# A fused attention and MLP layer on one core: bias added in two halves, a 16-bit sum of sizes, and new orders for front, steady loop and tail

## The chip, the core and the metric

One NeuronCore of a Trainium2 chip runs the whole program. PE is the matmul engine, DVE, ACT and POOL (GpSimd) are the vector, scalar and general engines, SP issues transfers. The metric is device time in microseconds, the median of the runs.

## What is computed

4 x 1024 tokens of width 512 pass one transformer layer, in float32:

```
q = x @ Wq (16 heads of 32); k = x @ Wk; v = x @ Wv (one head of 32, shared by all)
rotary embedding on the first 16 of 32 dimensions of q and k
attn = softmax(q k^T / sqrt(32) + mask), mask: 0 <= i - j < 128
x = layernorm(x + (attn @ v) @ Wo + bo)
gate = silu((x @ e4m3(gate_w)) * gate_scale); up = (x @ e4m3(up_w)) * up_scale
x = layernorm(x + ((gate * up) @ e4m3(down_w)) * down_scale)      # inner width 1536
```

The three MLP weights are rounded to 8-bit floats; the kernel does this rounding itself.

## The kernel before

The tokens are cut into 16 groups of 256, two tiles of 128 each. For precision most matmuls are made of a high and a low part. Everything stays on the chip but x, the output and a detour of q through DRAM that rearranges it by heads.

The work of a group is cut into steps, each of which belongs to one engine and often has namesakes on others that continue it. In the lists a step reads name.arguments:group. Each engine runs its own list in exactly that order and waits on semaphores for what it needs, so the lists set everything. FIRST is an explicit list up to the point at which three groups are under way; there the number behind the colon is the group. ORDER is one iteration of the steady loop, in which the number is an age: in iteration n, step s:a works on group n - a. Before the change iterations n = 3 to 18 all use ORDER, and a step whose group does not exist (16 and more) is left out. So the tail, n = 16 to 18, is the plain list with holes.

The steps that matter here:

- XT: PE transposes x, ACT and DVE split it into high and low. Q, KV: PE projects. KE (ACT) and KX (PE) turn k and v back into rows; KV on DVE, five small operations, adds the halves and rotates k; KV on ACT takes absolute values of v and sums them up; KH (ACT, DVE) splits k; KT (PE, ACT) transposes it into `k_stack`. VB on DVE makes the power-of-two scale of v out of the sum of sizes, which a matmul against a column of ones' kind spreads over the partitions; VH, VL split v.
- Q on DVE turns q (two operations for Q.0), QA on POOL adds the two parts, QH.0 (ACT, POOL) splits them; QH.1 (ACT) and Q.1 (DVE) split the unrotated half; QP and QS on SP park q in DRAM and load it back by heads.
- S.a.r: scores of tile a, four heads r (PE), merged and masked by ACT and DVE, with the row maximum; E: exponentials (ACT); R, N: reciprocal (DVE) and normalising (POOL). PT: transposing the probabilities (PE), splitting them (ACT, DVE); PM on DVE masks a second copy of them. PV, PW: probabilities times v. O2 (ACT), O3 (DVE): split that output; WO (PE): output projection.
- XB on POOL adds the bias `bo` to the residual x, which LR on SP has loaded into `x1`, for both tiles in one operation. LN1 (DVE) adds WO's result; LNS, LN2: layernorm; X1T: transpose.
- G.i, U.i: gate and up, block i of 12 (PE); A1, A2, B: silu, product, high and low part of it (ACT, DVE, POOL); DN.i: down projection (PE). Y, YA, YS, YN: second residual and layernorm (DVE, POOL); ST stores.
- Only in FIRST: C.k loads a chunk of MLP weights; W (ACT, POOL), WE, WA (DVE) round it to 8 bits, in 36 chunks. SW splits the attention weights, SW.4 that of `Wo`. IN makes constants out of loaded ones. Z and SC are PE's fill-in and scale transposes.

The sum of sizes is part of KT before: PE waits for `v_summed` and `k_split`, makes one matmul of `v_sum` (float32) against `v_weigh` (float32, 2 columns), and then two transposes. LN1 of either tile waits for the one signal of XB.

## Time and profile before

| | us |
|---|---|
| runs: median (range) of 3 | 1031.13 (1030.66 to 1618.9) |
| profiled execution | 1030.49 |
| span of its trace | 1028.7 |
| PE / DVE / ACT / POOL busy | 958.0 / 824.3 / 627.4 / 447.9 |
| mean granted clock of PE | 0.969 |

The span runs from the first to the last instruction in the trace. Busy times of PE are those of pipelined matmuls, so a high share does not mean that it runs at its peak. In timelines a bracket tells how long the engine was idle before an instruction and which instruction of which engine released it. The granted clock is a share of full speed: 1.00 is 2.4 GHz and 0.50 is 1.2 GHz.

### The profile page before, as it was taken

The page shows a single profiled execution, that of the slowest core. Times are in us where ns is not written, and L with a number is a line of the kernel's source. Part 1 is how long each engine was busy: PE and PEld are TensorE (multiplying, and loading weights), DVE is VectorE, ACT ScalarE, POOL GpSimd, SP SyncE. Part 2 cuts the span into 40 slices and gives each one's busy share as a digit, 9 for nine tenths or more (in the row PEclk, how much of TensorE's full clock was granted, in tenths as well). Part 3 has the DMA queues.
Part 4 walks back from the last instruction along what each step waited for, and adds up shares of the span by engine and source line. Part 5 has one row for each costly group of instructions (what it writes and reads, how often), then busy time and mean ns, then how long its engine had stood idle before and what let it go on. Part 6 is the DMA issues. An engine that isn't in the chain of part 4 may idle for free.

```text
span 1028.7 us, 21214 instructions
## 1 busy us (share of the span) xinstructions
PE 958.0 (93%) x7305; PEld 793.8 (77%) x7305; DVE 824.3 (80%) x1704; ACT 627.4 (61%) x1937; POOL 447.9 (44%) x576
## 2 busy tenths in 40 slices
PE   4367889999999999999999999999999999999896
PEld 3255667978888887978888887978888887978585
DVE  3798899879797878869797878969797878969664
ACT  3473766657576666657576666657576666757421
POOL 1244365354535354354535344354535344354422
PEclk9578999999999999999999999999999999999899
DMA  7937424160604225160604325160604325150000
GB/s 194 243 108 191 119 73 120 43 161 26 161 18 133 70 79 124 43 161 26 161 19 127 76 74 129 42 162 27 157 21 124 80 69 135 42 124 33 11 22 20
DMA packets 80154, 96.35 MB, mean 94 GB/s; under 512 B 9240, under 2 KB 60848, under 8 KB 75952
## 3 DMA queue, kind: packets, MB, share of 16 engines
q1 hardware_dynamic: 78464, 93.83, 34.0%
q8 instruction: 58, 0.95, 0.4%
q10 hardware_dynamic: 1584, 1.18, 0.4%
q14 instruction: 48, 0.39, 0.1%
HBM read 69.82 MB, written 25.17 MB: 92 GB/s over the span
## 4 chain that ended last, share of the span: by engine, by line
PE 86%; DVE 7%; issue 2%; ACT 2%; POOL 1%; DMA 1%; ACTq 0%; DVEq 0%; POOLq 0%
PE down L747 17%; PE gu L733 16%; PE gu L734 15%; PE pair L658 6%; PE turned L671 5%; PE turned L699 4%; PE turned L569 3%; PE pair L633 3%; PE pair L634 3%; PE turned L571 3%; PE pair L635 3%; PE turned L570 3%; PE turned L719 1%; PE turned L589 1%; DVE grid L890 1%
## 5 line engine op out<-in xcount | busy, mean ns | idle before, releaser
L827 ACT ACTIVATE prob<-prob,top 128x128 f32<-128x128 f32 x512 | 198.0, 391 | 23.3 <-DVE top L982 23.3
L1132 POOL TENSOR_TENSOR hid_lo<-mlp_tmp,hid_hi 128x256 fp32r<-128x256 f32 x192 | 141.4, 740 | 156.4 <-ACT hid_hi L860 156.2
L1123 POOL TENSOR_TENSOR prob<-prob,recip 128x512 f32<-128x512 f32 x128 | 139.9, 1099 | 127.3 <-DVE recip L987 127.0
L733 PE MATMUL gu<-x1t_hi,gate_q 128*128 128x256 f16 x768 | 180.5, 275 | 4.9 <-DVE mlp_tmp L1047 2.7
L733 PE MATMUL gu<-x1t_hi,up_q 128*128 128x256 f16 x768 | 179.9, 275 | 0.0
L734 PE MATMUL gu<-x1t_lo,gate_q 128*128 128x256 f16 x768 | 179.6, 274 | 0.0
L734 PE MATMUL gu<-x1t_lo,up_q 128*128 128x256 f16 x768 | 179.5, 274 | 0.0
L747 PE MATMUL down<-down_q,hid_hi 128*128 128x512 f32 x384 | 157.4, 410 | 0.0
L747 PE MATMUL down<-down_q,hid_lo 128*128 128x512 f32 x384 | 151.2, 394 | 0.0
L854 ACT ACTIVATE mlp_tmp<-gu,half_g 128x256 f32<-128x256 f32 x192 | 89.5, 467 | 60.4 <-PE gu L734 60.4
L834 ACT ACTIVATE pt<-turned 128x512 f16<-128x512 f32 x128 | 76.3, 596 | 79.0 <-PE turned L671 79.0
L860 ACT ACTIVATE hid_hi<-mlp_tmp 128x256 fp32r<-128x256 f32 x192 | 79.4, 413 | 71.8 <-DVE mlp_tmp L1047 62.4
L992 DVE SCALAR_TENSOR_TENSOR pt<-turned,pt 128x512 f16<-128x512 f32 x128 | 87.8, 686 | 28.7 <-ACT pt L834 26.9
L658 PE MATMUL pair<-k_stack,q_stack 128*128 128x256 f32 x512 | 94.2, 308 | 11.8 <-DVE prob L979 10.8
L733 PEld LDWEIGHTS gu<-x1t_hi,gate_q 128*128 128x128 bf16 x768 | 75.3, 98 | 35.2 <-issue 23.4
L821 ACT ACTIVATE prob<-pair,pos 128x512 f32<-128x512 f32 x128 | 87.4, 683 | 21.6 <-PE pair L658 19.0
L979 DVE COPY_PREDICATED prob<-seen_q,pair 128x512 f32<-128x512 uint8 x128 | 93.3, 729 | 8.2 <-ACT prob L821 7.6
L827 ACT ACTIVATION_READ_ACCUMULATOR prob<-prob,top 128x1 f32 x512 | 97.4, 190 | 0.0
L1041 DVE SCALAR_TENSOR_TENSOR mlp_tmp<-mlp_tmp,gu 128x256 f32<-128x256 f32 x192 | 79.0, 412 | 19.4 <-ACT mlp_tmp L854 19.3
L658 PEld LDWEIGHTS pair<-k_stack,q_stack 128*128 128x128 f32 x512 | 73.0, 197 | 27.8 <-DVE prob L979 14.6
L999 DVE TENSOR_TENSOR ptc<-pt,seen_h 128x1024 f16<-128x1024 f16 x128 | 92.7, 725 | 0.0
L1047 DVE SCALAR_TENSOR_TENSOR mlp_tmp<-gu,half_gu,mlp_tmp 128x256 f32<-128x256 f32 x192 | 91.4, 476 | 0.8
(119 smaller groups left out, 2161.1 us busy)
## 6 DMA issues: line engine op xcount, KB each, us to landing
q_stack<-q_bounce SPq DMA_DIRECT2D x64, 512.0 KB, 8.1
q_bounce<-q_parts SPq DMA_DIRECT2D x64, 256.0 KB, 2.8
xin<-in_L_attn_x SPq DMA_DIRECT2D x16, 512.0 KB, 11.1
x<-in_L_attn_x SPq DMA_DIRECT2D x16, 512.0 KB, 3.7
out<-x SPq DMA_DIRECT2D x16, 512.0 KB, 2.8
turn<-const_ident SPq DMA_DIRECT2D x16, 384.0 KB, 11.8
stage<-in_L_ffn_gate_w SPq DMA_DIRECT2D x12, 256.0 KB, 4.9
stage<-in_L_ffn_up_w SPq DMA_DIRECT2D x12, 256.0 KB, 3.7
```

The costliest lines, as they stand in the source:

```text
L658: last = nc.tensor.matmul(pair[:, n // 2, (n % 2) * 2 * P:(n % 2 + 1) * 2 * P], q_stack[:, a, HQ * r + n, :], keys, start=True, stop=True)
L733: nc.tensor.matmul(gu[:, i % 2, u, :], w[:, i, c, :], x1t_hi[:, c, :], start=(c == 0), stop=False)
L734: last = nc.tensor.matmul(gu[:, i % 2, u, :], w[:, i, c, :], x1t_lo[:, c, :], start=False, stop=(c == DC - 1))
L747: last = nc.tensor.matmul(down[:, a, :], part[:, i % HID, a * P:(a + 1) * P], down_q[:, i, :], start=(i == 0 and n == 0), stop=(i == IC - ...
L827: last = nc.scalar.activation(prob_of[a][:, h, :], prob_of[a][:, h, :], ACT.Exp, bias=top[:, h:h + 1], accum_out=total_of[a][:, h:h + 1])
L854: nc.scalar.activation(tanh_t[:, i % 2, :], gu[:, i % 2, 0, :], ACT.Tanh, scale=half_g[:, i:i + 1]).then_inc(tanh_done[0], 1)
L979: nc.vector.copy_predicated(p4, seen_q[:].unsqueeze(1).broadcast_to([P, HQ, P]), scores[:, :, 1, :]).then_inc(s_merged[0], 1)
L992: nc.vector.scalar_tensor_tensor(out=pt[:, r, 1, :, :].rearrange("p h n -> p (h n)"), in0=bank_c, scalar=P_SCALE, in1=pt[:, r, 0, :, :].re ...
L999: nc.vector.tensor_tensor(ptc[:, r, :, :, :].rearrange("p u h n -> p (u h) n"), pt[:, r, :, :, :].rearrange("p u h n -> p (u h) n"), seen_ ...
L1047: nc.vector.scalar_tensor_tensor(out=hid_t[:, i % 2, :], in0=gu[:, i % 2, 1, :], scalar=half_gu[:, i:i + 1], in1=silu_t[:, i % 2, :], op0= ...
L1123: nc.gpsimd.tensor_tensor(p4, p4, recip_of[a][:, HQ * r:HQ * r + HQ].unsqueeze(2) .broadcast_to([P, HQ, P]), ALU.mult).then_inc(normalised ...
L1132: nc.gpsimd.tensor_tensor(hid_lo[:, i % HID, :], hid_t[:, i % 2, :], hid_hi[:, i % HID, :].bitcast(F32), ALU.subtract).then_inc(hid_split[ ...
```

## The change

- XB becomes two steps, XB.0 and XB.1, of one tile each; `xb_done` counts two per group, and LN1 of tile a waits for its own half.
- The sum of sizes: ACT copies `v_sum` into a 16-bit `v_size` after it has been summed up; `v_weigh` is 16-bit; the matmul becomes a step KB of its own on PE, with its own signal `size_full` for VB. KT keeps the two transposes.
- FIRST and ORDER are new lists of the same steps (with KB and the two XB). A2.9:0 leaves DVE's FIRST and VB:2 joins it.
- LAST is an explicit list of the last four iterations, n = 15 to 18; the loop with ORDER runs n = 3 to 14.

The diff, cut:

```diff
     "tensor": """
-        XT.0:0 XT.1:0 Q.0:0 Q.1:0 KV:0 SC:0 KX:0 KT:0 S.0.0:0 Z.6:0 S.0.1:0 S.0.2:0 PT.0.0:0 S.0.3:0 S.1.0:0 XT.0:1
-        S.1.1:0 PT.0.1:0 XT.1:1 S.1.2:0 Z.2:0 PT.0.2:0 S.1.3:0 PT.0.3:0 KV:1 Q.0:1 KX:1 PV.0:0 PW.0:0 Z.1:0 WO.0:0
...
+        XT.0:0 XT.1:0 KV:0 Z.6:0 Q.0:0 Q.1:0 KX:0 Z.2:0 SC:0 KB:0 KT:0 S.0.0:0 S.0.1:0 S.0.2:0 PT.0.0:0 S.0.3:0
...
-        SW.0:0 XT.0:0 SW.1:0 SW.2:0 XT.1:0 W.0:0 SW.3:0 QH.0:0 QH.1:0 KE:0 W.1:0 W.2:0 W.3:0 W.4:0 SW.4:0 W.5:0 W.6:0
...
+        SW.0:0 XT.0:0 SW.1:0 SW.2:0 XT.1:0 SW.3:0 W.0:0 KE:0 W.1:0 QH.0:0 W.2:0 QH.1:0 SW.4:0 W.3:0 KV:0 KH:0 KT:0
...
-        XT.0:0 SW.0:0 SW.1:0 XT.1:0 SW.2:0 WE.0:0 SW.3:0 WA.0:0 Q.0:0 IN:0 WE.1:0 Q.1:0 WA.1:0 WE.2:0 WA.2:0 SW.4:0
-        WE.3:0 WE.4:0 KV:0 WA.3:0 WA.4:0 WE.5:0 KH:0 VB:0 WA.5:0 WE.6:0 WE.7:0 WA.6:0 S.0.0:0 WA.7:0 S.0.1:0 R.0.0:0
-        S.0.2:0 WE.8:0 WE.9:0 PT.0.0:0 S.0.3:0 WA.8:0 WE.10:0 WA.9:0 WE.11:0 S.1.0:0 R.0.1:0 XT.0:1 PM.0.0:0 S.1.1:0
-        R.0.2:0 WA.10:0 R.0.3:0 PT.0.1:0 XT.1:1 PM.0.1:0 WE.12:0 S.1.2:0 PT.0.2:0 WA.11:0 WA.12:0 S.1.3:0 PM.0.2:0
...
+        XT.0:0 SW.0:0 XT.1:0 SW.1:0 SW.2:0 WE.0:0 SW.3:0 WE.1:0 WA.0:0 Q.0:0 WE.2:0 Q.1:0 WE.3:0 KV:0 KH:0 WA.1:0 IN:0
+        VB:0 WA.2:0 WE.4:0 WA.3:0 WE.5:0 SW.4:0 WA.4:0 WE.6:0 WE.7:0 WA.5:0 S.0.0:0 S.0.1:0 R.0.0:0 WA.6:0 S.0.2:0
+        R.0.1:0 WA.7:0 PT.0.0:0 S.0.3:0 PM.0.0:0 PT.0.1:0 S.1.0:0 WE.8:0 WE.9:0 PM.0.1:0 S.1.1:0 WE.10:0 WA.8:0
+        R.0.2:0 VL:0 XT.0:1 R.0.3:0 S.1.2:0 WE.11:0 XT.1:1 WA.9:0 WA.10:0 R.1.0:0 PT.0.2:0 S.1.3:0 PT.0.3:0 PM.0.2:0
...
-        C.0:0 C.1:0 C.4:0 C.2:0 C.3:0 C.7:0 L.3:0 QP.0:0 C.5:0 QP.1:0 C.6:0 LD:0 QS:0 C.8:0 C.9:0 C.11:0 C.10:0 LD:1
...
+        C.0:0 C.1:0 C.3:0 C.5:0 C.2:0 C.7:0 C.6:0 L.3:0 QP.0:0 QP.1:0 C.4:0 QS:0 C.9:0 C.10:0 C.8:0 LD:1 C.11:0 C.12:0
...
 ORDER = {
     "tensor": """
-        U.7:3 WO.0:2 G.8:3 PT.1.0:2 DN.4:3 U.8:3 PT.1.1:2 G.9:3 U.9:3 PT.1.2:2 DN.5:3 DN.6:3 PT.1.3:2 G.10:3 U.10:3
-        PV.1:2 KT:1 PW.1:2 S.0.0:1 G.11:3 WO.1:2 S.0.1:1 U.11:3 X1T.0:2 DN.7:3 S.0.2:1 DN.8:3 DN.9:3 X1T.1:2 S.0.3:1
-        DN.10:3 DN.11:3 G.0:2 U.0:2 S.1.0:1 PT.0.0:1 XT.0:0 G.1:2 U.1:2 G.2:2 U.2:2 S.1.1:1 DN.0:2 PT.0.1:1 G.3:2
-        U.3:2 XT.1:0 G.4:2 U.4:2 S.1.2:1 DN.1:2 G.5:2 U.5:2 DN.2:2 PT.0.2:1 KV:0 S.1.3:1 G.6:2 KX:0 U.6:2 PT.0.3:1
-        Q.0:0 DN.3:2 Q.1:0 PV.0:1 PW.0:1 G.7:2
+        U.7:3 WO.0:2 G.8:3 KB:1 KT:1 PT.1.0:2 DN.4:3 U.8:3 PT.1.1:2 DN.5:3 G.9:3 PT.1.2:2 DN.6:3 U.9:3 PT.1.3:2 G.10:3
+        U.10:3 PV.1:2 PW.1:2 S.0.0:1 G.11:3 WO.1:2 S.0.1:1 U.11:3 DN.7:3 X1T.0:2 DN.8:3 S.0.2:1 DN.9:3 X1T.1:2 DN.10:3
+        S.0.3:1 DN.11:3 G.0:2 U.0:2 PT.0.0:1 XT.0:0 S.1.0:1 G.1:2 U.1:2 G.2:2 U.2:2 DN.0:2 G.3:2 U.3:2 S.1.1:1 G.4:2
+        U.4:2 PT.0.1:1 XT.1:0 DN.1:2 G.5:2 S.1.2:1 U.5:2 DN.2:2 PT.0.2:1 KV:0 S.1.3:1 G.6:2 U.6:2 PT.0.3:1 Q.0:0 KX:0
+        Q.1:0 PV.0:1 DN.3:2 PW.0:1 G.7:2
...
-        PT.0.2:1 A1.5:2 KE:0 S.1.3:1 E.1.1:1 PT.0.3:1 E.1.2:1 QH.0:0 A1.6:2 O2.0:1 QH.1:0 B.5:2 B.6:2 A1.7:2 E.1.3:1
...
+        PT.0.2:1 B.3:2 S.1.3:1 KE:0 B.4:2 VH:1 E.1.2:1 A1.6:2 PT.0.3:1 KV:0 KH:0 QH.1:0 QH.0:0 O2.0:1 E.1.3:1 A1.7:2
...
-        S.1.2:1 PT.0.2:1 PM.0.0:1 S.1.3:1 A1.5:2 VL:1 PM.0.1:1 PT.0.3:1 PM.0.2:1 Q.0:0 PM.0.3:1 A2.5:2 KV:0 R.1.0:1
-        O3.0:1 Q.1:0 R.1.1:1 A1.6:2 A2.6:2 LN1.0:1 A1.7:2 LNS.0:1 R.1.2:1 PT.1.0:1 A2.7:2 PM.1.0:1 KH:0 PT.1.1:1
...
+        A2.4:2 S.1.2:1 YN.1:3 PT.0.2:1 S.1.3:1 PM.0.0:1 VL:1 PM.0.1:1 PM.0.2:1 PT.0.3:1 PM.0.3:1 KV:0 Q.0:0 A1.5:2
+        R.1.1:1 A1.6:2 A2.5:2 Q.1:0 R.1.2:1 O3.0:1 A2.6:2 KH:0 LN1.0:1 A1.7:2 LNS.0:1 PT.1.0:1 A2.7:2 PM.1.0:1
...
-        B.4:2 QA:0 QH:0 XB:1 B.5:2 N.1.0:1 N.1.1:1 B.6:2 N.1.2:1 LNS.0:1 B.7:2 N.1.3:1 B.8:2 B.9:2 LNS.1:1 B.10:2
-        B.11:2 N.0.0:0 KV:0 N.0.1:0 N.0.2:0 B.0:1 B.1:1 YS.0:2 B.2:1 YS.1:2 N.0.3:0 B.3:1
+        B.3:2 N.1.0:1 B.4:2 QA:0 KV:0 QH:0 XB.0:1 XB.1:1 B.5:2 N.1.1:1 LNS.0:1 B.6:2 N.1.2:1 N.1.3:1 B.7:2 B.8:2 B.9:2
+        LNS.1:1 B.10:2 B.11:2 N.0.0:0 B.0:1 N.0.1:0 YS.0:2 N.0.2:0 B.1:1 B.2:1 YS.1:2 N.0.3:0
     """,
     "sync": """
         QP.0:1 QP.1:1 QS:1 LD:0 ST:3 LR:1
+    """,
+}
...
+LAST = {
+    "tensor": """
...
+        G.2:14 S.1.1:15 U.2:14 G.3:14 U.3:14 DN.0:14 PT.0.2:15 G.4:14 U.4:14 DN.1:14 S.1.2:15 G.5:14 DN.2:14 U.5:14
+        DN.3:14 PT.0.3:15 S.1.3:15 G.6:14 U.6:14 PV.0:15 PW.0:15 G.7:14 U.7:14 WO.0:15 G.8:14 PT.1.0:15 U.8:14 DN.4:14
...
+    "gpsimd": """
+        B.3:13 B.4:13 QA:15 XB.0:14 XB.1:14 QH:15 N.1.0:14 N.1.1:14 B.5:13 N.1.2:14 KV:15 B.6:13 N.1.3:14 B.7:13
+        LNS.0:14 B.8:13 B.9:13 B.10:13 LNS.1:14 N.0.0:15 B.11:13 N.0.1:15 B.0:14 B.1:14 N.0.2:15 YS.0:13 YS.1:13
+        B.2:14 N.0.3:15 B.3:14 N.1.0:15 B.4:14 XB.0:15 XB.1:15 B.5:14 N.1.1:15 N.1.2:15 B.6:14 B.7:14 N.1.3:15
+        LNS.0:15 B.8:14 B.9:14 LNS.1:15 B.10:14 B.11:14 B.0:15 B.1:15 B.2:15 B.3:15 B.4:15 B.5:15 B.6:15 YS.0:14
+        B.7:15 B.8:15 B.9:15 YS.1:14 B.10:15 B.11:15 YS.0:15 YS.1:15
...
-        v_sum, v_weigh, v_floor = sb("v_sum", [P, 1]), sb("v_weigh", [P, 2]), sb("v_floor", [P, 2])
+        v_sum, v_weigh, v_floor = sb("v_sum", [P, 1]), sb("v_weigh", [P, 2], BF16), sb("v_floor", [P, 2])
+        v_size = sb("v_size", [P, 1], BF16)
         v_bits, v_bound, v_scale = sb("v_bits", [P, 2], I32), sb("v_bound", [P, 2, 2]), sb("v_scale", [P, 1])
         prob_of = [sb(f"prob{a}", [P, H, P]) for a in range(TILES)]
         top = sb("top", [P, H])
@@ -336,14 +400,14 @@
 
         xt_hi_done = signal("xt_hi_done", 2)
         xt_split = signal("xt_split", 2)
-        xb_done = signal("xb_done")
+        xb_done = signal("xb_done", 2)
         v_hi_done = signal("v_hi_done")
         k_hi_done = signal("k_hi_done")
         k_rotated = signal("k_rotated")
         kv_read = signal("kv_read")
         k_split = signal("k_split")
         v_split = signal("v_split")
-        v_summed = signal("v_summed")
+        v_added, v_summed, size_full = signal("v_added"), signal("v_summed"), signal("size_full")
         kt_copied = signal("kt_copied")
         q_turned = signal("q_turned", 2)
         q_rotated = signal("q_rotated")
@@ -404,8 +468,10 @@
 
             for group, s in steps_of(FIRST[name]):
                 step(s, (None, group))
-            for n in range(RAMP, GROUPS + AGES - 1):
+            for n in range(RAMP, GROUPS - 1):
                 peeled(n)
+            for group, s in steps_of(LAST[name]):
+                step(s, (None, group))
 
         def chunk_src(k):
             i, kind = divmod(k, 3)
@@ -634,12 +700,14 @@
                             nc.tensor.matmul(bank, w_lo_c, xt_hi[:, c, :], start=False, stop=False)
                             last = nc.tensor.matmul(bank, w_hi_c, xt_lo[:, c, :], start=False, stop=(c == DC - 1))
                     last.then_inc(q_full[0], 1)
+                elif what == "KB":
+                    wait(pe, v_summed, g, 1)
+                    wait(pe, q_turned, g, 2)
+                    nc.tensor.matmul(bank_a[:, TILES * P:TILES * P + 2], v_size[:].broadcast_to([P, P]), v_weigh[:], start=True,
+                                     stop=True).then_inc(size_full[0], 1)
                 elif what == "KT":
                     wait(pe, k_split, g, 1)
                     wait(pe, q_turned, g, 2)
-                    wait(pe, v_summed, g, 1)
-                    nc.tensor.matmul(bank_a[:, TILES * P:TILES * P + 2], v_sum[:].broadcast_to([P, P]), v_weigh[:], start=True,
-                                     stop=True)
                     for a in range(TILES):
                         last = nc.tensor.transpose(bank_a[:, a * P:(a + 1) * P],
                                                    k_part[:, a, :, :].rearrange("p u n -> p (u n)"), ident[:])
@@ -780,7 +848,9 @@
                 elif what == "KV":
                     wait(act, kv_read, g, 1)
                     nc.scalar.activation(v_pair[:].rearrange("p k a n -> p (k a) n"), v_f, ACT.Abs, scale=V_PART,
-                                         accum_out=v_sum[:]).then_inc(v_summed[0], 1)
+                                         accum_out=v_sum[:]).then_inc(v_added[0], 1)
+                    wait(act, v_added, g, 1)
+                    nc.scalar.activation(v_size[:], v_sum[:], ACT.Copy).then_inc(v_summed[0], 1)
                 elif what == "VH":
                     wait(act, v_paired, g, 2)
                     wait(act, scale_done, g, 1)
@@ -939,6 +1009,7 @@
                 elif what == "VB":
 
                     wait(dve, kt_copied, g, 1)
+                    wait(dve, size_full, g, 1)
                     nc.vector.tensor_scalar(v_bits[:], bank_a[:, TILES * P:TILES * P + 2].bitcast(I32), EXPONENT, None,
                                             ALU.bitwise_and).then_inc(bits_done[0], 1)
                     wait(dve, bits_done, g, 1)
@@ -1010,7 +1081,7 @@
                     a, = args
                     y = x1[:, par, a, :]
                     wait(dve, wo_full, g, a + 1)
-                    wait(dve, xb_done, g, 1)
+                    wait(dve, xb_done, g, a + 1)
                     nc.vector.tensor_tensor(y, bank_c, y, ALU.add).then_inc(wo_added[0], 1)
                 elif what == "LNS":
                     a, = args
@@ -1099,8 +1170,8 @@
                     if off == 0 and reg is None:
                         pool.wait_ge(c_in[0], 16 * 2)
                     wait(pool, r_in, g, 16)
-                    nc.gpsimd.tensor_tensor(x1[:, par, :, :], x1[:, par, :, :], bias_o[:].unsqueeze(1).broadcast_to([P, TILES, D]),
-                                            ALU.add).then_inc(xb_done[0], 1)
+                    a, = args
+                    nc.gpsimd.tensor_tensor(x1[:, par, a, :], x1[:, par, a, :], bias_o[:], ALU.add).then_inc(xb_done[0], 1)
                 elif what == "KV":
                     wait(pool, v_summed, g, 1)
                     before = v_f[:, 1:3, :] if par else v_f[:, 3::-3, :]
```

## Rows read from the trace of the kernel before

**Rows 1.** The page, part 1: busy time, share and instructions by engine.

```profile
PE 958.0 (93%) x7305; PEld 793.8 (77%) x7305; DVE 824.3 (80%) x1704; ACT 627.4 (61%) x1937; POOL 447.9 (44%) x576
```

**Rows 2.** Stretches: length; busy PE, PEld, DVE, ACT, POOL; clock, DMA, GB/s.

```profile
38.00:72.00 34.00, 22.99 (x110) 19.76 (x109) 29.30 (x54) 22.89 (x75) 11.39 (x15) 0.61 0.64 178
...
72.00:101.00 29.00, 19.54 (x133) 13.68 (x134) 25.74 (x45) 13.12 (x35) 17.16 (x18) 0.84 0.60 160
...
101.00:147.00 46.00, 38.52 (x291) 30.99 (x290) 41.23 (x77) 31.59 (x105) 20.72 (x22) 0.95 0.36 99
...
208.00:266.00 58.00, 57.98 (x456) 48.56 (x455) 47.66 (x102) 37.57 (x119) 26.04 (x34) 1.00 0.34 90
...
950.00:957.00 7.00, 3.50 (x35) 2.04 (x37) 6.81 (x11) 3.96 (x19) 2.38 (x1) 0.89 0.22 76
...
957.00:961.00 4.00, 4.00 (x28) 2.25 (x17) 1.63 (x4) 1.41 (x3) 1.99 (x3) 0.50 0.00 0
...
961.00:965.00 4.00, 4.00 (x19) 3.15 (x18) 0.29 (x1) 2.01 (x9) 1.42 (x2) 0.83 0.00 0
```

**Rows 3.** Timeline of PE, WO.0's first matmul: start, length, engine, line, operation.

```profile
147.75 0.48 PE L569 MATMUL turned<-wo_hi,o_hi 128*128 128x512 f32 x1
...
208.73 0.48 PE L569 MATMUL turned<-wo_hi,o_hi 128*128 128x512 f32 x1
...
846.36 0.48 PE L569 MATMUL turned<-wo_hi,o_hi 128*128 128x512 f32 x1
```

**Rows 4.** Timeline of PE, the tail; brackets: idle before, its releaser.

```profile
953.66 0.40 PE L699 MATMUL turned<-pt,v_hi 128*32 128x512 f16 x4 [1.57 <-DVE pt L992]
...
956.42 0.62 PE L699 MATMUL turned<-ptc,v_hi 128*32 128x512 f16 x4 [1.93 <-DVE ptc L999]
...
977.71 0.50 PE L569 MATMUL turned<-wo_hi,o_hi 128*128 128x512 f32 x1 [0.60 <-DVE o_lo L1006]
```

**Rows 5.** Timeline of PE, the sum of sizes and the step after it.

```profile
454.24 0.38 PE L641 MATMUL pair<-v_weigh,v_sum 128*128 128x2 f32 x2
...
454.48 0.42 PE L644 MATMUL pair<-ident,k_part 128*128 128x128 f32 x2
```

**Rows 6.** Timeline of ACT, one steady iteration: A1.6, then O2.0.

```profile
437.59 0.46 ACT L854 ACTIVATE mlp_tmp<-gu,half_g 128x256 f32<-128x256 f32 x1
...
439.00 0.69 ACT L840 ACTIVATE o_hi<-turned,v_bound 128x512 fp32r<-128x512 f32 x1 [0.95 <-PE turned L699]
```

**Rows 7.** Timeline of POOL and DVE in the tail: XB, and two PM.

```profile
952.83 2.38 POOL L1102 TENSOR_TENSOR x<-x,bias_o 128x1024 f32<-128x1024 f32 x1 [4.23 <-DMA x<-in_L_attn_x]
...
953.52 2.84 DVE L999 TENSOR_TENSOR ptc<-pt,seen_h 128x1024 f16<-128x1024 f16 x2
```

**Rows 8.** Groups of instructions by line: count, busy us, mean ns, idle before.

```profile
L1123 POOL TENSOR_TENSOR prob<-prob,recip 128x512 f32<-128x512 f32 x128 | 139.9, 1099 | 127.3 <-DVE recip L987 127.0
...
L890 DVE SCALAR_TENSOR_TENSOR grid<-far,near 128x512 bf16<-128x512 fp8e4 x36 | 29.3, 819 | 0.0
```

**Rows 9.** Timeline of DVE, same iteration: KV (first, last), O3.0, LN1.0.

```profile
436.19 0.28 DVE L927 COPY kv_f<-turned 128x128 f32<-128x128 f32 x1
...
437.24 0.19 DVE L937 TENSOR_TENSOR k_rot<-k_rot,k_part 128x32 f32<-128x32 f32 x1
...
439.72 0.75 DVE L1006 SCALAR_TENSOR_TENSOR o_lo<-turned,v_bound,o_hi 128x512 fp32r<-128x512 f32 x1 [2.20 <-ACT o_hi L840]
...
443.61 0.69 DVE L1014 TENSOR_TENSOR x<-turned,x 128x512 f32<-128x512 f32 x1 [1.62 <-PE turned L571]
```

**Rows 10.** Timeline of PE, front: sum of sizes ahead of the first KT.

```profile
37.65 0.58 PE L641 MATMUL pair<-v_weigh,v_sum 128*128 128x2 f32 x2 [11.69 <-DVE k_part L955]
```

**Rows 11.** Timeline of DVE, front: split of wo, then the first S.0.0.

```profile
30.81 2.29 DVE L912 SCALAR_TENSOR_TENSOR wo_lo<-prob,wo_hi 128x2048 fp32r<-128x2048 f32 x1 [1.21 <-ACT wo_hi L771]
...
42.06 0.71 DVE L979 COPY_PREDICATED prob<-seen_q,pair 128x512 f32<-128x512 uint8 x1
```

**Rows 12.** Timeline of POOL, the steady iteration of rows 6 and 9: XB.

```profile
439.00 2.37 POOL L1102 TENSOR_TENSOR x<-x,bias_o 128x1024 f32<-128x1024 f32 x1
```

More of the change, by code:

```diff
@@ L95 @@
+        G.3:0 KX:2 PT.0.1:1 U.3:0 G.4:0 S.1.2:1 U.4:0 DN.0:0 PT.0.2:1 DN.1:0 DN.2:0 S.1.3:1 G.5:0 U.5:0 PT.0.3:1 G.6:0
+        Q.0:2 Q.1:2 DN.3:0 U.6:0 PV.0:1 PW.0:1 G.7:0
     """,
     "scalar": """
[L97 to L99 removed]
```

125 lines of the change are left out of this document (87 added, 38 removed).

## Prediction

> **What bounds the kernel now.** I read the page first: PE is busy 93% of the span, DVE 80%, ACT 61%, POOL 44% [rows 1]. Such means mix stages, so the table of stretches comes next [rows 2]. It shows three stages. From 208 us on PE is busy 57.98 of 58 us at full clock, and DVE has 10 us of slack: the steady stage, bound by PE. Ahead of it, from 38 to 147 us, PE works 22.99 + 19.54 + 38.52 = 81 of 109 us, 63 of them at a granted clock of 0.61 to 0.84, and DVE works 29.30 + 25.74 + 41.23 = 96.3. That is the front, which FIRST orders; DVE bounds it, as it also quantises all the weights there. Third, the tail: from 957 to 961 us PE works at a clock of 0.50, the lower of its two levels.
>
> The timeline of PE gives the steady period, from WO.0 to the next WO.0. From 208.73 to 846.36 there are 11, so 637.63 / 11 = 57.97 us each; the first iteration under ORDER takes 208.73 - 147.75 = 60.98 [rows 3]. The same view shows PE's waits in the tail, 1.57, 1.93 and 0.60 us [rows 4], around the fall of the clock.
>
> The profiled execution took 1030.49 us, 1.8 us more than its span; the median of the three runs is 1031.13. The sum goes against 1030.5.
>
> **Steady stage: ORDER, KB, the halves of XB.** ORDER now serves n = 3 to 14, twelve iterations. PE is full, so only its own work or a new wait can move the period.
>
> - The sum of sizes is two fp32 matmuls now, 454.24 to 454.48, so 0.24 us [rows 5]; it becomes one 16-bit matmul of two columns. No row has that shape. It costs between nothing and 0.24; I take 0.10, nearer nothing, as it is one instruction in place of two. Saved: 0.14.
> - Neighbours in PE's list differ in kind (16-bit, fp32r, transpose) at 46 places in the new list, at 41 in the old. Five more changes cost between nothing and, at the 0.24 us of those two whole matmuls for each, 1.2 us. As 41 changes already lie in a period without idle, I take the near end, 0.03 each: 0.15 lost.
> - ACT gets one copy of one column behind KV. It can't cost more than O2.0, a copy of 512 columns, with 0.69 us [rows 6]: at most 16 x 0.69 = 11 us on an engine that is idle 39% of the span.
> - XB takes 2.38 us for 1024 columns [rows 7]. A half has the size of N, two inputs of 128x512, 1.10 us in the mean [rows 8]; two halves 2.2 us. Bounds: 2.2, and 4.8 if a half costs what the whole does. POOL is idle more than half of the time, which hides both.
>
> The sum is 0.0 us per iteration (bounds -0.24 and +1.2). Then the waits. KX moves behind Q.0, and on DVE the five operations of KV now stand ahead of the two that turn q. These five take from 436.19 to 437.24 + 0.19, so 1.24 us [rows 9]. QA on POOL and QH.0 on ACT come that much later, and behind QH.0 in ACT's queue stands O2.0, for which DVE's O3.0, and then PE's WO.0, wait. Before, O2.0 came after A1.6 (0.46 us) and 0.95 us of idle time, released by PW.0 [rows 6]. A1.6 has left that place, so 0.95 + 0.46 = 1.41 us cover the 1.24; KX itself delays PW.0 as much as q. I count no wait, but 0.17 us of margin is the narrowest place of the list.
>
> KT moves from behind PV.1 to behind G.8, which comes after WO.0. In the iteration shown WO.0 was done at 443.61 [rows 9], so KT could not start before that. Its partner KH is queued on DVE behind O3.0 and A2.6. O3.0 ended at 439.72 + 0.75 = 440.5, so KH can be through by 441.2 or so: over 2 us of margin. The early KT also frees S.0.0 from waiting on it; PE had no idle time there, so that is worth nothing.
>
> The first iteration is 3.0 us over the period, the end of the front's delay. With part of that gone I take half back: 1.5 us (bounds 0 and 3.0).
>
> **Front: FIRST.** PE stands still 11.69 us before the first KT [rows 10]. It waits for DVE's KH, which stands behind the split of wo, begun at 30.81 after 1.21 us of idle and 2.29 long [rows 11]. The new lists project K and V ahead of Q, and put KV and KH on DVE ahead of that split. The wait goes; what is late next is DVE itself, whose first S.0.0 began at 42.06 [rows 11]. Ahead of it the new list has one WA less, 0.82 us [rows 8], and the 1.21 us of idle before the split can be filled, as it now stands further back: 2.0 us, so S.0.0 near 40.0. More than that needs DVE to be idle less, and less than nothing is unlikely, as the same work stands there in an order with K first.
>
> After that DVE is the bound, and its list holds the same operations as before but for one small one each way (A2.9:0 leaves, VB:2 joins). So only idle time can be won. From 38 to 147 us it is 4.70 + 3.26 + 4.77 = 12.7 us [rows 2]. A new order wins some and makes new waits: between nothing and 12.7 I take a quarter, 3.0, since no single wait stands out behind the first. Front: 2.0 + 3.0 = 5.0 us (bounds 0 and 14.7).
>
> **Tail: LAST.** The old tail runs the plain list with the missing groups dropped, so PE runs ahead of DVE: it waits 1.57 us for a PT and 1.93 for a PM [rows 4]. In the second wait DVE has two PMs that take 2.84 us together, while XB holds POOL from 952.83 for 2.38 us [rows 7]. Behind it the clock is 0.50 for 4 us and 0.83 for 4 more [rows 2], which costs 4 x 0.50 + 4 x 0.17 = 2.7 us. With the 0.60 that makes 1.57 + 1.93 + 0.60 + 2.7 = 6.8 us, all that can be won, as PE is busy in the rest. Between PT.0.3 and PV.0 of group 15 the old list has only DN.3 left, since both Q are gone; LAST puts S.1.3, G.6 and U.6 there. I take 5.5 (bounds 0 and 6.8).
>
> The Trainium skill, page "SBUF — State Buffer", section "Who interferes with whom", has DVE and GpSimd share a port pair, an exclusive lock held for a whole instruction. The long PMs beside XB agree with that. By the rule a half holds DVE about 1.1 us instead of 2.38; but if the second half follows before DVE gets in, the split wins nothing, and LAST's order alone must remove the 1.93.
>
> **Sum.** 5.0 + 1.5 + 0.0 + 5.5 = 12 us; 1030.5 - 12 = 1018.5.
>
> **Rivals.**
> - *The front gains nothing.* DVE's list is the same, so an earlier start may only turn into waits further on. For it: DVE is busy 86 to 90% of each stretch from 38 to 147 us. Against it: 12.7 us of idle. The tail and the half iteration remain, 7 us: 1023.5.
> - *The front packs.* Three quarters of the idle go: 2.0 + 9.5, with 3.0 in the first iteration and 6.8 in the tail 21.3 us: 1009. Against it: those waits come from PE, ACT and POOL alike, and one list must please all.
> - *A new wait in every iteration; the one that ends slower.* Place: KT behind KH, by way of POOL. XB's halves now stand behind QH in POOL's queue, 1.24 us later than before, and KH reads two SBUF tiles, as PM does. XB began at 439.00 [rows 12]; from 440.2 on two halves last until 442.4, and KH, held like the PMs in the tail, ends near 442.7, with KT after 443.6: 0.9 us and the length of G.8 are left. A POOL that is 2 us late uses that up, as does an O2.0 that is late by more than 0.17. Each us per iteration costs 12 us: from 1.0 us the gain is gone, from 2.8 the kernel is over 2% slower. At 1.5 us: 1018.5 + 18 = 1036.5. For it: twelve repeats of a small margin. Against it: POOL's idle half. The lock on the page of the Trainium skill named above is what would hold KH there.
> - *The tail stays.* DVE, not the order, sets it: DVE worked 6.81 us of the 7 from 950 to 957 [rows 2]. Then 1024.
>
> **Chances and range.** Forecast (1011 to 1026) 0.62; nothing in the front 0.12; packed front 0.08; new wait 0.10; tail unchanged 0.08. Range 1007 to 1031: the low end is the packed front and 2 us, the high end a gain eaten by a wait of one us; outside it lie most of the new-wait case and little of the packed one. The forecast's own range is 1011 to 1026. Two per cent, about what a measurement of this kernel can tell from no change, are 20.6 us, so faster means under 1010.5: the packed case and a sliver of the forecast, 0.11. Slower, over 1051.7, takes a wait of 2.8 us per iteration: 0.03. Within 2%: 0.86.
>
> **What would show it.** Right: a period of 57.7 to 58.2 us without idle ahead of WO.0 or KT; the wait before the first KT down to a few us and DVE's first S.0.0 near 40.0; WO.0 of n = 3 some 5 us before 147.75; no clock of 0.50 after 950 us and under 1.5 us of idle there; XB in two instructions of 1.0 to 1.3 us. Wrong: a wait of PE at KB, KT or WO.0 that recurs; a WO.0 of n = 3 that is not earlier; halves of over 2 us; waits in the tail that only moved to another PM or O3.

## The result, and the profile after

The change makes the kernel 0.6% faster: 1025.08 us (1024.34 to 1025.64) after 1031.13, a ratio of 0.9945, 95% interval 0.9932 to 0.9958. That is 6.0 us, half of the 12 us that the prediction had, and the time lies inside its range. The ratio leaves out the one run of the kernel before that took 1618.9 us. The profiled execution has a span of 1023.1 us after 1028.7, so 5.6 us less.

The page, part 1 (busy time, share, instructions), answers to [rows 1]:

```profile
PE 953.9 (93%) x7289; PEld 782.5 (76%) x7289; DVE 828.2 (81%) x1704; ACT 623.0 (61%) x1953; POOL 453.0 (44%) x592
```

The 16 matmuls that PE has less are the sums of sizes, one in place of two; ACT's 16 more are the 16-bit copies, POOL's the second halves of XB.

PE's timeline, the first matmul of WO.0 for groups 1, 2, 13, 14 and 15, answers to [rows 3]:

```profile
142.16 0.48 PE L635 MATMUL turned<-wo_hi,o_hi 128*128 128x512 f32 x1
...
202.93 0.48 PE L635 MATMUL turned<-wo_hi,o_hi 128*128 128x512 f32 x1
...
838.00 0.48 PE L635 MATMUL turned<-wo_hi,o_hi 128*128 128x512 f32 x1
...
901.60 0.78 PE L635 MATMUL turned<-wo_hi,o_hi 128*128 128x512 f32 x1
...
954.63 0.48 PE L635 MATMUL turned<-wo_hi,o_hi 128*128 128x512 f32 x1
```

These starts cut the span into the prediction's four terms:

| part | before | after | change | forecast |
|---|---|---|---|---|
| start to WO.0 of group 1 (front) | 147.75 | 142.16 | -5.6 | -5.0 |
| first iteration under ORDER | 60.98 | 60.77 | -0.2 | -1.5 |
| 11 steady periods | 637.63 | 635.07 | -2.6 | 0.0 |
| WO.0 of group 13 to the end of the span (below: the tail) | 182.3 | 185.1 | +2.8 | -5.5 |

The sum is -5.6. The terms miss by 0.6, 1.3, 2.6 and 8.3 us; that the total is no further off is luck, as the front and the steady loop gave more than forecast. The tail got longer, and the steady period shorter: 635.07 / 11 = 57.73 against 57.97.

The stretches (length; busy PE, PEld, DVE, ACT, POOL; clock, DMA, GB/s) answer to [rows 2]; the third ends at WO.0 of group 1, as that of before did near it, the last two lie behind the longest wait of the new tail:

```profile
38.00:72.00 34.00, 21.80 (x122) 18.82 (x126) 28.41 (x54) 23.14 (x75) 13.55 (x17) 0.64 0.62 169
72.00:101.00 29.00, 18.31 (x98) 11.72 (x87) 23.15 (x42) 12.16 (x33) 15.62 (x18) 0.71 0.78 205
101.00:142.16 41.16, 38.02 (x310) 32.59 (x308) 39.45 (x82) 32.05 (x100) 21.57 (x25) 0.96 0.27 79
208.00:266.00 58.00, 57.98 (x456) 47.83 (x454) 48.33 (x102) 37.48 (x121) 26.20 (x35) 1.00 0.34 91
...
898.00:902.00 4.00, 4.00 (x29) 2.71 (x22) 1.38 (x5) 3.30 (x13) 1.72 (x2) 0.61 0.00 0
902.00:906.00 4.00, 4.00 (x19) 3.01 (x19) 1.81 (x4) 1.23 (x5) 4.00 (x7) 0.97 0.42 131
```

PE's timeline, first the sum of sizes, the first KT and the first scores [rows 10], then a steady sum and KT [rows 5], then the four longest waits of the tail [rows 4]:

```profile
29.66 0.19 PE L706 MATMUL pair<-v_weigh,v_size 128*128 128x2 bf16 x1 [4.26 <-ACT v_size L853]
30.18 0.69 PE L712 MATMUL pair<-ident,k_part 128*128 128x128 f32 x2 [0.33 <-DVE k_part L1026]
38.79 0.77 PE L726 MATMUL pair<-k_stack,q_stack 128*128 128x256 f32 x2 [7.92 <-DMA q_stack<-q_bounce]
...
841.76 0.17 PE L706 MATMUL pair<-v_weigh,v_size 128*128 128x2 bf16 x1
841.79 0.42 PE L712 MATMUL pair<-ident,k_part 128*128 128x128 f32 x2
...
860.85 0.39 PE L726 MATMUL pair<-k_stack,q_stack 128*128 128x256 f32 x1 [0.76 <-DVE prob L1050]
866.14 0.36 PE L726 MATMUL pair<-k_stack,q_stack 128*128 128x256 f32 x1 [0.87 <-DVE prob L1050]
897.81 0.40 PE L767 MATMUL turned<-ptc,v_hi 128*32 128x512 f16 x4 [1.91 <-DVE ptc L1070]
918.02 0.50 PE L635 MATMUL turned<-wo_hi,o_hi 128*128 128x512 f32 x1 [0.91 <-DVE o_lo L1077]
```

The 11.69 us wait of the front is now 4.26, but the first scores wait 7.92 us for the load of q_stack: they start 0.7 us earlier than before (38.79, before 39.48), as the load was issued 0.75 us earlier (30.69, before 31.44). The steady sum holds PE for 0.03 us, from 841.76 to the start of the next step at 841.79, in place of 0.24. The old waits of the tail, 1.57 and 1.93 us at 953 and 956, are gone; in their place one of 1.91 us stands in the iteration ahead, at 897.81. Its cause is in the timelines of DVE and POOL there; they answer to [rows 7]:

```profile
893.01 4.75 DVE L1070 TENSOR_TENSOR ptc<-pt,seen_h 128x1024 f16<-128x1024 f16 x3
...
892.17 1.66 POOL L1183 TENSOR_TENSOR q_cos<-q_cos,q_sin 128x512 f32<-128x512 f32 x1 [3.11 <-DVE q_sin L1036]
893.80 3.40 POOL L1174 TENSOR_TENSOR x<-x,bias_o 128x512 f32<-128x512 f32 x2
```

Three products of probabilities (PM) take 4.75 us; elsewhere four take 2.49 (below). QA and both halves of XB stand beside them, because LAST writes QA and XB of that iteration one behind the other ahead of QH; these too are long, a half 1.70 us where a steady half takes 1.3 (POOL's line L1174 has a mean of 1330 ns). It is the collision of [rows 7], in another iteration.

### The profile page after: what moved, and what is told of

Read it like the earlier page. It is cut to its first block, busy times and chain, and to the rows that moved or that the text cites. A ratio compares the mean times of both kernels' runs of the same rounds, so it can differ in the third digit from the quotient of the medians.

```text
span 1023.1 us, 21247 instructions
## 1 busy us (share of the span) xinstructions
PE 953.9 (93%) x7289; PEld 782.5 (76%) x7289; DVE 828.2 (81%) x1704; ACT 623.0 (61%) x1953; POOL 453.0 (44%) x592
## 4 chain that ended last, share of the span: by engine, by line
PE 83%; DVE 6%; ACT 3%; issue 3%; DMA 2%; POOL 1%; SPq 0%; ACTq 0%; DVEq 0%; POOLq 0%
PE down L815 16%; PE gu L801 16%; PE gu L802 15%; PE pair L726 6%; PE turned L739 5%; PE turned L767 4%; PE turned L635 3%; PE turned L636 3%; PE turned L637 3%; PE pair L699 2%; PE pair L701 2%; PE pair L700 2%; PE turned L655 1%; PE turned L787 1%; DVE ptc L1070 1%
## 5 line engine op out<-in xcount | busy, mean ns | idle before, releaser
L1194 POOL TENSOR_TENSOR prob<-prob,recip 128x512 f32<-128x512 f32 x128 | 142.3, 1113 | 73.4 <-DVE recip L1058 73.0
L815 PE MATMUL down<-down_q,hid_hi 128*128 128x512 f32 x384 | 164.1, 427 | 0.1
L726 PE MATMUL pair<-k_stack,q_stack 128*128 128x256 f32 x512 | 92.1, 304 | 16.2 <-DVE prob L1050 8.3
L1070 DVE TENSOR_TENSOR ptc<-pt,seen_h 128x1024 f16<-128x1024 f16 x128 | 97.8, 774 | 0.5
L726 PEld LDWEIGHTS pair<-k_stack,q_stack 128*128 128x128 f32 x512 | 75.6, 199 | 28.8 <-issue 15.1
```

The source lines that it names most:

```text
L726: last = nc.tensor.matmul(pair[:, n // 2, (n % 2) * 2 * P:(n % 2 + 1) * 2 * P], q_stack[:, a, HQ * r + n, :], keys, start=True, stop=True)
L815: last = nc.tensor.matmul(down[:, a, :], part[:, i % HID, a * P:(a + 1) * P], down_q[:, i, :], start=(i == 0 and n == 0), stop=(i == IC - ...
L1070: nc.vector.tensor_tensor(ptc[:, r, :, :, :].rearrange("p u h n -> p (u h) n"), pt[:, r, :, :, :].rearrange("p u h n -> p (u h) n"), seen_ ...
L1194: nc.gpsimd.tensor_tensor(p4, p4, recip_of[a][:, HQ * r:HQ * r + HQ].unsqueeze(2) .broadcast_to([P, HQ, P]), ALU.mult).then_inc(normalised ...
```

## The experiments

All orders are as changed unless the diff says otherwise. "Tail" is the stretch defined above, from the profiles. The table has what the texts below use; the ratio is to the kernel before on the same chip.

| run | ratio, 95% interval | us | WO.0 of group 1 | period | tail |
|---|---|---|---|---|---|
| changed kernel | 0.9945 [0.9932, 0.9958] | 1025.1 | 142.16 | 57.73 | 185.1 |
| changed kernel, again | 0.9941 [0.9929, 0.9954] | 1024.6 | 143.41 | 57.74 | 183.4 |
| without LAST | 0.9941 [0.9929, 0.9953] | 1023.5 | 142.22 | 57.73 | 183.2 |
| halves of XB late | 0.9967 [0.9955, 0.9979] | 1026.8 | 143.39 | 57.73 | 185.3 |
| products early | 0.9919 [0.9906, 0.9933] | 1022.5 | 143.93 | 57.73 | 181.6 |
| products early, XB ahead of QA | 0.9929 [0.9917, 0.9942] | 1023.2 | 144.08 | 57.73 | 181.9 |
| products early, scores later | 0.9942 [0.9929, 0.9956] | 1024.3 | 142.63 | 57.74 | 184.2 |
| LAST one iteration later | 0.9968 [0.9956, 0.9981] | 1027.7 | 143.14 | 57.73 | 186.1 |
| products early and cut | 0.9911 [0.9896, 0.9926] | 1021.2 | 143.67 | 57.75 | 180.6 |
| XB whole | 0.9942 [0.9930, 0.9955] | 1024.5 | 143.50 | 57.74 | 183.5 |
| 32-bit sum | 0.9963 [0.9951, 0.9975] | 1025.9 | 141.60 | 57.87 | 183.7 |
| old orders, new code | 0.9986 [0.9978, 0.9995] | 1028.9 | 146.70 | 57.84 | 181.4 |
| old FIRST | 1.0012 [1.0003, 1.0020] | 1031.8 | 148.05 | 57.73 | 183.5 |
| KT late, copy last | 1.0166 [1.0152, 1.0180] | 1047.5 | 143.65 | 59.41 to 61.01 | 184.9 |
| KT late | 0.9978 [0.9967, 0.9988] | 1028.1 | 141.75 | 58.15 | 184.1 |

### The changed kernel again

> The changed kernel itself, beside the next three on one chip. Every theory: 0.9945 of the kernel before within 0.0015; period 57.74; the 1.91 us wait near 898; the front's WO.0 of group 1 within 1.2 us of 142.16, the scatter that the four runs with its FIRST and its 16- or 32-bit sum have had so far (141.60 to 143.39).

So it was. The wait was 1.70 us at 899.23, but behind it the clock stayed at 1.00, where the first profile had 0.61. Its tail is 183.4, 1.1 us over the old one and not 2.8; most of the 1.7 us between the two profiles is the clock (4 x 0.39 = 1.6 us).

### Without LAST

```diff
-            for n in range(RAMP, GROUPS - 1):
+            for n in range(RAMP, GROUPS + AGES - 1):
                 peeled(n)
-            for group, s in steps_of(LAST[name]):
-                step(s, (None, group))
```

> The changed kernel without LAST: the order of the steady iterations is followed to the end, all else as changed (1025.1 us, profiled 1024.8). Theory A, that LAST itself costs time because its GpSimd list sets the rotation sum and both bias halves of group 14 beside VectorE's products of probabilities: the stretch from WO.0 of group 13 to the end, 185.1 us as changed, falls to the 182.3 of the kernel before or under it, so 1021.5 to 1022.5 us. Rival B, that the tail grew because of the two-op bias or the new order whoever writes the last iterations: the stretch stays near 185, 1024 to 1026 us. Rival C, that LAST gains something which the collision only hides: 1026 us or more.

Between A and B: the tail is 183.2 and the ratio that of the changed kernel. LAST as written is worth nothing against ORDER run to its end. It loses 1.6 us in the two iterations from WO.0 of group 13 to that of group 15 (115.0 in the second profile, against 113.4 without LAST) and gains 1.4 behind them (68.4 against 69.8). ORDER has one wait there that is longer than any of LAST's; PE's timeline:

```profile
945.66 0.40 PE L704 MATMUL turned<-pt,v_hi 128*32 128x512 f16 x4 [3.54 <-DVE pt L1000]
```

### Taking the collision apart: XB late, products early

```diff
 LAST, gpsimd, XB late:
-  QA:15 XB.0:14 XB.1:14 QH:15
+  QA:15 QH:15 XB.0:14 XB.1:14
 LAST, vector, products early (a run of its own):
-  PT.0.3:14 KV:15 A1.5:13 Q.0:15 PM.0.0:14 A2.5:13 PM.0.1:14 PM.0.2:14 PM.0.3:14
+  PT.0.3:14 PM.0.0:14 PM.0.1:14 PM.0.2:14 PM.0.3:14 KV:15 A1.5:13 Q.0:15 A2.5:13
```

> The changed kernel, in LAST's GpSimd list the two bias halves of group 14 moved from before the split of the query half to behind it, where the steady order has them. Theory A, that the collision of these halves with VectorE's products makes the 1.91 us wait at 897.81 and the low clock of 895 to 902 us (0.77, some 1.6 us): the wait falls under 0.7 us, since only the rotation sum is left beside the products, and the time falls by 2 to 3.3 us, to 1021.8 to 1023.1. Rival D, that VectorE's list alone is late there (the products stand behind the key and query copies): the wait stays over 1.5 us and the time within 0.7 of 1025.1.

> The changed kernel, in LAST's VectorE list the four products of probabilities of group 14 moved from behind the key and query copies of group 15 to ahead of them; GpSimd's list stays. Theory A, the collision: at 889.4 to 892 GpSimd has nothing, so four products take 2.5 us instead of 5.4 and the 1.91 us wait goes; the key and query chain comes 2.5 us later, and so GpSimd's rotation sum and bias halves, and the probabilities behind them. If that chain has room, WO.0 of group 14 comes 3.3 us earlier and the time is 1021.5 to 1022.5; if not, the loss comes back at the next transposes as when the halves were moved, 1024 to 1026. Rival D, VectorE is just short of time there: WO.0 of group 14 gains under 1 us, 1024.5 to 1025.5.

Both take the 1.91 us wait away. The first leaves DVE's list as it is, so the collision with XB made the wait, and rival D (DVE's list alone) falls. DVE and POOL with XB late, then with early products:

```profile
894.06 2.58 DVE L1070 TENSOR_TENSOR ptc<-pt,seen_h 128x1024 f16<-128x1024 f16 x3
...
900.61 2.59 POOL L1174 TENSOR_TENSOR x<-x,bias_o 128x512 f32<-128x512 f32 x2
```

```profile
891.14 2.49 DVE L1070 TENSOR_TENSOR ptc<-pt,seen_h 128x1024 f16<-128x1024 f16 x4
...
897.59 2.52 POOL L1174 TENSOR_TENSOR x<-x,bias_o 128x512 f32<-128x512 f32 x2
```

Apart, each is short. Only the second gains time: 0.9919 against 0.9941 on the same chip, 2.2 us, with a tail of 181.6. It beats both kernels. With XB late the expected 2 to 3.3 us did not come, and the ratio rose instead: from WO.0 of group 13 to that of group 14 it takes 60.28 us against 63.60 (62.24 in the second profile), but to the next one 56.54 against 53.03 (52.75). XB then stands ahead of N.1.0 and B.5 in POOL's queue, and PE waits for these:

```profile
904.25 0.66 PE L739 MATMUL turned<-ident,prob 128*128 128x128 f32 x4 [0.65 <-POOL prob L1194]
...
905.93 0.50 PE L815 MATMUL down<-down_q,hid_hi 128*128 128x512 f32 x1 [1.02 <-POOL hid_lo L1203]
```

From 906 to 910 us the granted clock is 0.59, which costs 4 x 0.41 = 1.6 us. Without that the tail would be 183.7 (an estimate), so the move of XB alone gains about what it loses, and most of the rise is the clock.

### Both moves at once

```diff
 LAST, gpsimd, beside the early products:
-  QA:15 XB.0:14 XB.1:14 QH:15
+  XB.0:14 XB.1:14 QA:15 QH:15
```

> As the run with the early products, and the two bias halves ahead of the rotation sum in GpSimd's list, so that they stand beside the key and query copies (the residual lands near 892.4) and GpSimd does not wait for the rotation. Theory A: no wait over 0.7 us from 886 to 902, clock 1.00 there, no new wait at the next transposes: 1021 to 1022.3 us. Rival D: as without the second move, or 1025.

The second move adds nothing: 0.9929, tail 181.9, as rival D had it.

### Do the other waits of the tail go by order?

```diff
 LAST, tensor, beside the early products:
-  X1T.0:13 S.0.2:14 DN.8:12 DN.9:12 X1T.1:13 S.0.3:14 DN.10:12 S.1.0:14 DN.11:12
+  X1T.0:13 DN.8:12 S.0.2:14 DN.9:12 X1T.1:13 DN.10:12 S.0.3:14 DN.11:12 S.1.0:14
```

> The changed kernel with the early products of group 14 as in the run before, and in LAST's TensorE list the scores S.0.2 and S.0.3 of group 14 each one down step later, as the steady order has them. The waits of 0.76 and 0.84 us at 862 and 868 are for VectorE's mask ahead of the scores. Theory A, that waits of this stretch are made by the list: both go, WO.0 of group 13 to the end falls from 181.6 to 180.0 us, the ratio from 0.9919 to 0.9904. Rival H, that VectorE's chain sets the pace there: the waits move to the scores or the transposes behind them and the stretch stays at 181.6.

The two waits for DVE (0.76 and 0.84 us) went, and two for POOL came, at the down steps that now stand ahead:

```profile
863.98 0.51 PE L815 MATMUL down<-down_q,hid_hi 128*128 128x512 f32 x1 [0.53 <-POOL hid_lo L1203]
...
867.53 0.50 PE L815 MATMUL down<-down_q,hid_hi 128*128 128x512 f32 x1 [1.89 <-POOL hid_lo L1203]
```

The tail is 2.6 us longer than before this move. Of this 1.7 us is the clock, 0.57 from 868 to 872 us, behind the second of these waits. Rival H had the waits move but the stretch stay; it was worse than that, and the engine was POOL.

### LAST one iteration later

```diff
-            for n in range(RAMP, GROUPS - 1):
+            for n in range(RAMP, GROUPS):
                 peeled(n)
 LAST, all lists: the steps of that iteration left out
 LAST, vector:  A2.9:13 ahead of O3.1:14
 LAST, scalar:  B.0:14 ahead of PT.0.1:15
```

> The changed kernel, with the steady order kept for the iteration of group 15 and LAST from the next one on (two steps moved to fit the seam). By the two profiles: WO.0 of group 13 at 838.1, the steady iteration 57.7, LAST's next iteration 53.0, from its WO.0 to the end 68.5: span 1017.3, so 1018.5 to 1020 us. Rival: LAST's short 53.0 was paid by the long iteration ahead of it (work that had been done early), so that the next one takes 55 to 56 us after a steady one: 1021 to 1023 us.

Neither: 1027.7 us. After a steady iteration LAST's next one takes 59.93 us, not 53.0 or 56. PE waits 1.01, 2.90 and 1.69 us in it for POOL's N (at 926, 935 and 943). The 53.0 was paid for by the 62 to 64 ahead of it: the two iterations together take 115.0 to 116.6 us with LAST, 113.4 with ORDER and 117.7 here, with a clock of 0.66 from 935 to 939 us.

### Less work for DVE

```diff
+                    m = P // 8 if reg is None and off >= GROUPS - 2 else P
-                    nc.vector.tensor_tensor(ptc[:, r, :, :, :]..., pt[:, r, :, :, :]..., ...)
+                    nc.vector.tensor_tensor(ptc[:, r, :, :, 0:m]..., pt[:, r, :, :, 0:m]..., ...)
```

> The changed kernel with the early products of group 14 and, for groups 14 and 15, only 16 of 128 columns of each product of probabilities with the mask (left out: the other 7 in 8 columns, so the last two groups are wrong). That takes some 16 x 0.5 = 8 us of work from VectorE in the last 180 us and leaves the orders. Theory H, that VectorE's load sets the tail: its waits fall together and the stretch from WO.0 of group 13 to the end goes from 181.6 to 178 us or less, the time to 1019 or less. Theory J, that single chains of TensorE, ScalarE, VectorE and GpSimd set it, each with its own latency: only the 0.37 us wait for a product and its like go, 180.8 to 181.6 us, 1021.7 to 1022.5.

The tail falls by 1.1 us to 180.6, near theory J's 180.8 and far from 178. DVE's products from 840 us on take 6.9 us in place of 14.4. So 7.5 us less work on DVE give 1.1: its load does not set the tail. The waits for the mask (0.76 and 0.87 us) and for o_lo (0.92 us) stay.

### Is the split of XB worth anything?

```diff
-                    a, = args
-                    nc.gpsimd.tensor_tensor(x1[:, par, a, :], x1[:, par, a, :], bias_o[:], ALU.add).then_inc(xb_done[0], 1)
+                    nc.gpsimd.tensor_tensor(x1[:, par, :, :], x1[:, par, :, :], <bias_o for both tiles>,
+                                            ALU.add).then_inc(xb_done[0], 2)
```

> The changed kernel with the bias added to both tiles in one operation, at the place of the first half. Theory A: the lock goes by the engine's whole stay, and two halves back to back are no better than one whole, so the 1.7 to 1.9 us wait near 898 and the period stay: 1024.5 to 1025.5, 0.9945 within 0.0015. Rival: the split lets VectorE in between, so the whole one lengthens the wait near 898 by 0.5 us or more and the time by 1 us or more.

Nothing: 0.9942. The whole operation and the same three products:

```profile
894.34 4.77 DVE L1070 TENSOR_TENSOR ptc<-pt,seen_h 128x1024 f16<-128x1024 f16 x3
...
895.13 2.83 POOL L1173 TENSOR_TENSOR x<-x,bias_o 128x1024 f32<-128x1024 f32 x1
```

4.77 us beside one operation of 2.83, 4.75 beside two of 3.40 together. Taken singly, the operations of the changed kernel are these (products and halves):

```profile
893.01 1.38 DVE L1070 TENSOR_TENSOR ptc<-pt,seen_h 128x1024 f16<-128x1024 f16 x1
893.80 1.73 POOL L1174 TENSOR_TENSOR x<-x,bias_o 128x512 f32<-128x512 f32 x1
894.31 1.77 DVE L1070 TENSOR_TENSOR ptc<-pt,seen_h 128x1024 f16<-128x1024 f16 x1
895.50 1.71 POOL L1174 TENSOR_TENSOR x<-x,bias_o 128x512 f32<-128x512 f32 x1
896.01 1.75 DVE L1070 TENSOR_TENSOR ptc<-pt,seen_h 128x1024 f16<-128x1024 f16 x1
```

Their ends are 894.39, 895.53, 896.08, 897.21 and 897.76: a half ends 1.14 us after a product, a product 0.55 us after a half, so the two engines take turns. With XB whole the same three products take 1.38, 2.87 and 0.68 us. So theory A's time came, but the rival's step did too: the split lets DVE in between the halves. It wins nothing, because the last product then waits for the second half.

### The steady period: format, order, and the code alone

```diff
 32-bit sum:
-        v_size = sb("v_size", [P, 1], BF16)
+        v_size = sb("v_size", [P, 1])
 (and v_weigh likewise)
 old orders, new code: FIRST and ORDER of before, no LAST,
-  KT:1        XB:1
+  KB:1 KT:1   XB.0:1 XB.1:1
```

> The changed kernel with the sum of sizes kept at 32 bit (the size and its weights are fp32, all orders as changed). Theory A, that the steady gain of 0.235 us an iteration is the matmul's own time on TensorE (0.24 us in the kernel before, about 0.03 as changed): the period goes from 57.74 back to 57.93 to 57.97 and the time to 1027.5 to 1028.5 us. Rival E, that the new place of the transposes of K gives the gain and the format gives nothing: period 57.74, 1025.1 us. By the 0.14 us of the prediction: period 57.88, 1027 us.

> The kernel before's three orders with the changed code alone: the 16-bit sum right ahead of the transposes of K, the bias in two operations one behind the other, no LAST. By the steps as I read them after the result: 0.2 us a period from the 16-bit sum over 14 iterations, nothing from the split, front and tail as before: 1031.1 less 2.8 = 1027.8 to 1028.9 us, WO.0 of group 1 near 147.6, the tail stretch 182 to 182.5. Rival: the split lets VectorE in at 952.8 to 955.2 and takes the 1.93 us wait away: tail 180 and 1026 us. Rival: both edits worth nothing without the orders: 1031 us.

The period is 57.87 with the 32-bit sum and 57.84 with the old orders. So the 16-bit sum gives 0.13 to 0.14 us a period, the prediction's 0.14, and the order another 0.10; neither theory A nor E holds alone. What the sum holds of PE goes by its place: the 32-bit one 0.14 us in the new order (842.93 to 843.07), where it has 0.24 in the old, the 16-bit one 0.03 to 0.04 in either. The code alone gives 1.4 us (0.9986), at the weak end of what was expected. Its tail still has the waits of [rows 4], with two halves in place of the whole:

```profile
951.55 0.40 PE L703 MATMUL turned<-pt,v_hi 128*32 128x512 f16 x4 [1.56 <-DVE pt L999]
...
954.49 0.40 PE L703 MATMUL turned<-ptc,v_hi 128*32 128x512 f16 x4 [2.10 <-DVE ptc L1006]
```

### The place of KT

```diff
 ORDER, tensor:
-  G.8:3 KB:1 KT:1 PT.1.0:2 ... PV.1:2 PW.1:2
+  G.8:3 PT.1.0:2 ... PV.1:2 KB:1 KT:1 PW.1:2
 ORDER, scalar (first run: KT:0 behind O2.1:1 A1.10:2):
-  KT:0 B.8:2 A1.9:2 PT.1.3:1 B.9:2 O2.1:1 A1.10:2
+  B.8:2 A1.9:2 PT.1.3:1 B.9:2 A1.10:2 KT:0 O2.1:1
 ORDER, vector:  VB:0 near the end becomes VB:1 behind A2.9:3 (FIRST and LAST follow)
```

> The changed kernel, with the sum of sizes and the transposes of K of the steady order back behind PV.1, where the kernel before had them (ScalarE's copy of them and VectorE's bound go back too). The order gives 0.10 us a period beside the 0.14 of the 16-bit sum (57.97, 57.84 with the sum alone, 57.74 changed). Theory F, that this 0.10 is the place of the transposes, since S.0.0 then finds the copied K waiting: the period goes back to 57.84 and the time up by 1.1 us. Rival G, that it is the other neighbours in TensorE's list, or VectorE's and ScalarE's order: 57.74. The prediction's step, that the early place is worth nothing and more changes of kind cost 0.15, would have it at 57.6 to 57.74.

> As the run that put the transposes of K of the steady order back behind PV.1, but with ScalarE's copy of them ahead of its split of the second output (O2.1), as the kernel before had it; that run had the copy behind it, and TensorE waited 1.67 us in every period for k_stack. If the place alone is worth the 0.10 us that the order gains: period 57.84, 1026 us. If the wait was only ScalarE's order: 57.74 to 57.84 and no wait for k_stack. If the new order leaves no room for the late place whatever ScalarE does: a wait for k_stack or for o_lo of 0.5 us or more a period, 1031 us or more.

Both missed. With ACT's copy behind O2.1 every period has a wait of 1.67 us for k_stack; with the copy ahead of it, one of 0.41:

```profile
459.83 0.39 PE L726 MATMUL pair<-k_stack,q_stack 128*128 128x256 f32 x1 [1.67 <-ACT k_stack L881]
```

```profile
449.80 0.47 PE L726 MATMUL pair<-k_stack,q_stack 128*128 128x256 f32 x2 [0.41 <-ACT k_stack L881]
```

58.15 - 57.73 is that 0.41. In the new order the early KT, with ACT's copy and VB moved along, is thus worth 0.41 us a period, 4.5 us over 11 periods (the ratios give 3.5 us). In the old order PE did not wait there [rows 2]. So the 0.10 is not the place alone; which of the other moves gives it stays open.

### The front with the old FIRST

FIRST of the kernel before, with KB ahead of each KT, the halves in place of XB, and A2.9:0, B.3:1 and VB:2 moved over the seam to fit ORDER.

> The changed kernel with FIRST of the kernel before (the sum of sizes right ahead of each transpose of K, the bias halves in place of the whole; one copy of values moved so that the new ORDER can follow). Theory A, that the front's gain lies in FIRST's order: the PE wait before the first transpose of K is near 11.7 us again, WO.0 of group 1 at 146.7 to 147.8 where the kernels with the new FIRST have 141.6 to 144.1 (mean 143.0), the time 3.5 to 5 us above the changed kernel, a ratio of 0.9980 to 0.9990. Rival, that the gain in the front comes from the code (16-bit sum, halves) and not the order: 0.9945. The steady period stays 57.74 by both.

The wait before the first KT is back and WO.0 of group 1 comes at 148.05:

```profile
37.26 0.19 PE L705 MATMUL pair<-v_weigh,v_size 128*128 128x2 bf16 x1 [10.88 <-ACT v_size L852]
```

The ratio is 1.0012 where the changed kernel has 0.9941 to 0.9945: 7 us, more than expected, because the first iteration takes 63.97 us in place of 60.8 as well. Against the second profile of the changed kernel 4.6 us are the front's, and 3.1 lie at the seam to an ORDER that the old FIRST was not made for. The new FIRST is the change's main gain; under the old one the new ORDER and LAST are worth nothing, while the code alone with the old orders has 0.9986.

## Why the gain was half of the forecast

**Front, 5.0: the size held, the reasons did not.** Profiles with the new FIRST have WO.0 of group 1 at 141.60 to 144.08, those with the old one at 146.70 to 148.05: about 4.5 us. But the step that "what is late next is DVE itself", with 2.0 us to win up to its first S.0.0, failed. DVE's first S.0.0 came at 41.26, 0.8 us earlier and not 2.0, after a wait, and what was late next was the load of q_stack:

```profile
41.26 0.72 DVE L1050 COPY_PREDICATED prob<-seen_q,pair 128x512 f32<-128x512 uint8 x1 [1.32 <-ACT prob L891]
```

An emptier queue would win less than 1 us on that load; DMA issues (count, size, median us to landing) in the front, then from 906 to 920 us, where the only other issues are two parts of q_bounce:

```profile
q_stack<-q_bounce SPq DMA_DIRECT2D x4, 512.0 KB, 8.2
```

```profile
q_stack<-q_bounce SPq DMA_DIRECT2D x4, 512.0 KB, 7.4
```

The other 4.8 us of the front came behind S.0.0, and there the step that DVE's list holds the same operations, "So only idle time can be won", failed. DVE's idle time from 38 us to WO.0 of group 1 went from 12.7 to 34 + 29 + 41.16 - 28.41 - 23.15 - 39.45 = 13.2 us, and its work from 96.3 to 91.0 (counted from the start, from 115.9 to 109.8). The same operations became shorter. Groups of DVE from 26 us to WO.0 of group 1, before and after:

```profile
L999 DVE TENSOR_TENSOR ptc<-pt,seen_h 128x1024 f16<-128x1024 f16 x12 | 11.7, 976 | 0.0
...
L934 DVE TENSOR_TENSOR k_part<-kv_f,pos 128x32 f32<-128x32 f32 x3 | 2.7, 913 | 0.0
```

```profile
L1070 DVE TENSOR_TENSOR ptc<-pt,seen_h 128x1024 f16<-128x1024 f16 x12 | 9.0, 758 | 0.0
...
L1004 DVE TENSOR_TENSOR k_part<-kv_f,pos 128x32 f32<-128x32 f32 x3 | 0.6, 185 | 0.0
```

The products gain 2.7 us and k_part 2.1. Most of it is two operations that stood beside XB in the old front; timelines of DVE and POOL before:

```profile
72.83 2.38 DVE L934 TENSOR_TENSOR k_part<-kv_f,pos 128x32 f32<-128x32 f32 x1
72.78 2.37 POOL L1102 TENSOR_TENSOR x<-x,bias_o 128x1024 f32<-128x1024 f32 x1
...
133.08 2.86 DVE L999 TENSOR_TENSOR ptc<-pt,seen_h 128x1024 f16<-128x1024 f16 x1
132.79 2.59 POOL L1102 TENSOR_TENSOR x<-x,bias_o 128x1024 f32<-128x1024 f32 x1
```

The other two k_part took 0.18 and 0.19 us, and a product with nothing beside it takes 0.68, so these two collisions cost 2.2 us each, 4.4 us. In the new front no k_part and no product stands beside XB. The split alone does not do that: with the old orders and the new code the operations beside the halves are 1.29, 1.20 (the k_rot behind k_part) and 1.77 us. That these two were long for XB is read from the rows; that the front is shorter by them is argued from DVE's idle time, which stayed, as no run moved XB alone in FIRST.

**First iteration, 1.5: nothing.** 60.77 against 60.98, no more than the shorter period gives. The step that its 3.0 us over the period are "the end of the front's delay" failed: with the front 5.6 us earlier they are still 3.0. What FIRST leaves to ORDER does matter there, as the old FIRST under the new ORDER has 3.2 us more.

**Steady, 0.0: 2.6 us, undersized.** The 0.14 of the sum of sizes was the right size by luck: the 16-bit matmul holds PE for 0.03 us, not the 0.10 assumed, so the prediction's own working would have had 0.21, while the period gained 0.13 to 0.14. The step that five more changes of kind cost 0.15 failed; the order wins 0.10 with them. That the early KT is worth nothing holds for the old order, where PE did not wait, but not for the new one, where it saves a wait of 0.41. The margins on ACT and POOL held: PE has no wait at WO.0 or KT in the steady iterations, and the halves take 1.3 us where 1.1 was the estimate. So the rival with the new wait each period did not come.

**Tail, 5.5: the wrong sign.** This is the term that halved the gain: it lost 1.1 to 2.8 us. The step that failed is "all that can be won": that waits on the list could be taken out and PE would just be busy. LAST took out 1.57 + 1.93 us and put in 0.76 + 0.87 + 1.91 + 0.91 us and smaller ones. From WO.0 of group 13 to PE's last matmul (length; busy PE, PEld, DVE, ACT, POOL; clock, DMA, GB/s), before and after:

```profile
846.36:1019.41 173.05, 168.84 (x1253) 136.18 (x1250) 124.98 (x261) 92.62 (x281) 71.44 (x96) 0.98 0.22 58
```

```profile
838.00:1013.78 175.78, 168.83 (x1251) 134.15 (x1248) 127.49 (x257) 89.72 (x276) 73.73 (x96) 0.99 0.19 53
```

PE is idle for 4.2 us of it before and 6.95 after, 6.7 in the second profile, and 5.0 with the early products. With XB late, with the scores later and with LAST one iteration later PE's waits came back at POOL, and without LAST one of 3.54 us stands at DVE; only the early products kept their gain. The rival "the tail stays" had the nearer size, but not the reason: DVE's load is not what sets it, since 7.5 us less of it give 1.1 us. What does is not shown by one run; as far as they go, it is chains over PE, ACT, DVE and POOL, with too little other work for PE left behind each.

**The port.** The Trainium skill, page "SBUF — State Buffer", section "Who interferes with whom", has the port pair that DVE shares with GpSimd as an exclusive lock, and says that a DVE instruction with two SBUF inputs contends with a GpSimd instruction that reads SBUF. The trace agrees: a product (two inputs in SBUF) and a half of XB that stand side by side end in turn, 0.55 and 1.14 us apart. The prediction expected the split to win nothing only if the second half followed before DVE got in; DVE did get in between, and the split won nothing all the same (0.9942 with XB whole). The prediction knew this rule and looked for the collision where the old tail had it, and at KH in the steady loop; LAST put it elsewhere, and the front, where the rows show two collisions of 2.2 us, was not looked at.

## What to carry to other kernels

Look through every new list for SBUF operations of VectorE and GpSimd that fall side by side, not only where the old trace shows a collision: splitting one of them did not help here, moving one to where the other has nothing did, if nothing waited behind it. In a stage where the bound engine runs short of work, a wait taken away is a gain only if the next chain is ready; count what stands behind it on every queue before booking it. An operation's duration is not fixed by its shape (a k_part took 0.18 us alone and 2.38 beside XB), so a new order can shorten the work of a busy engine without giving it less to do; look at single operations, as a mean hides this.

## What the runs showed of the hardware that was not expected

- Two fp32 matmuls of two columns hold PE for 0.24 us in the old order's place and 0.14 in the new one, one 16-bit one for 0.03 to 0.04 in either; the period gains 0.13 to 0.14 by the format.
- Behind the same wait of 1.70 to 1.92 us in LAST the granted clock was 0.61 for 4 us in the first profile of the changed kernel, and 1.00 in six others: its second, and those with the whole XB, the 32-bit sum, the old FIRST and KT late (both). So part of a kernel's scatter, here 1.7 us of tail, is whether a wait is followed by the lower level (1.2 GHz) or not.
- A VectorE operation of 128x32 elements took 2.38 us beside one of GpSimd that took 2.37, and 0.18 to 0.19 without.
